# A second place for the attention scores of the last local batch, one bank fewer under gated chunk 5, and new lists of turns

**Trace summary.** How to read it: one execution, slowest core, us unless ns; L and a number is a source line. 1 busy time by engine, 2 the same in 40 slices (tenths; PEclk the granted TensorE clock), 3 DMA queues, 4 the chain that set the end, 5 groups by cost and what they waited for, 6 DMA issues and landing times.

```text
span 427.6 us, 10503 instructions; the slowest of 8 cores (421.3 to 427.6 us)
## 1 busy us (share of the span) xinstructions
PE 390.6 (91%) x3789; PEld 276.9 (65%) x3789; DVE 335.2 (78%) x764; ACT 297.4 (70%) x605; POOL 186.9 (44%) x289
## 2 busy tenths in 40 slices
PE   6599788999997999999989899998999999989897
PEld 5445344457885677665545577776768687768687
DVE  4778789985137584979998889999899898965675
ACT  1318586884325475776678779899899999978742
POOL 6277551200001031222386959572939491841022
PEclk9869899999999999999999989999999999999999
DMA  6555222500001212123001070101010101010000
GB/s 163 124 128 143 69 63 59 138 4 2 1 0 24 54 23 57 33 73 109 3 3 28 2 205 16 33 2 40 15 27 2 41 2 39 2 40 15 2 14 25
DMA packets 26946, 19.43 MB, mean 45 GB/s; under 512 B 4208, under 2 KB 23664, under 8 KB 26896
## 3 DMA queue, kind: packets, MB, share of 16 engines
q1 hardware_dynamic: 24304, 17.59, 16.3%
q10 hardware_dynamic: 2592, 1.18, 1.1%
HBM read 8.60 MB, written 0.52 MB: 21 GB/s over the span
## 4 chain that ended last, share of the span: by engine, by line
PE 45%; DVE 13%; POOL 11%; issue 11%; ACT 10%; SPq 5%; DMA 4%; POOLq 0%; DVEq 0%; ACTq 0%
PE psum L85 17%; POOL local_qk L1539 5%; PE psum L593 4%; POOL local_rlength L1551 4%; DVE attention_row_max L631 4%; SPq L290 4%; ACT local_prob_q L1491 3%; PE psum L576 3%; PE psum L546 3%; PE psum L1961 2%; PE psum L1297 2%; PE psum L356 1%; PE psum L1272 1%; PE psum L881 1%; PE psum L1318 1%
## 5 line engine op out<-in xcount | busy, mean ns | idle before, releaser
L631 DVE TENSOR_REDUCE attention_row_max<-psum 128x2 f32<-128x512 f32 x128 | 81.8, 683 | 19.3 <-PE psum L546 18.2
L675 ACT ACTIVATE attention_prob<-psum 128x512 f32<-128x512 f32 x128 | 71.7, 598 | 27.0 <-PE psum L576 25.2
L1539 POOL TENSOR_TENSOR local_qk<-local_terms 128x256 f32<-128x256 f32 x64 | 46.3, 745 | 28.1 <-DVE local_terms L1363 28.0
L1551 POOL TENSOR_TENSOR local_rlength<-local_length_held,base_minus_half 128x8 f32<-128x8 f32 x32 | 53.4, 1670 | 2.7
L1491 ACT ACTIVATE local_prob_q<-psum,local_bias,local_rlength 128x128 f32<-128x128 f32 x128 | 48.3, 464 | 4.2 <-DVE local_bias L1398 4.0
L85 PE MATMUL psum<-local_w_qkv_parts,local_shifted_parts 128*128 128x512 f32 x144 | 45.4, 425 | 3.8 <-DVE local_terms L1363 1.4
L85 PE MATMUL psum<-network_hid,network_h_parts 128*128 128x512 f32 x192 | 47.2, 399 | 0.0
L576 PE MATMUL psum<-attention_q_stack,attention_k_stack 64*128 64x256 bf16 x256 | 41.0, 279 | 5.0 <-ACT attention_prob L675 2.1
L546 PE MATMUL psum<-attention_k_stack,attention_q_stack 64*128 64x256 bf16 x256 | 40.4, 285 | 4.3 <-DMA attention_k_stack<-attention_qk_part 1.9
L1363 DVE TENSOR_TENSOR local_terms<-psum,local_rotary 128x512 f32<-128x512 f32 x64 | 40.9, 681 | 1.0 <-ACT local_squares L1450 0.9
L85 PEld LDWEIGHTS psum<-network_hid,network_h_parts 128*128 128x128 f32 x192 | 35.1, 188 | 9.6 <-issue 1.7
(11 more groups left out here) (230 smaller groups left out, 957.1 us busy)
## 6 DMA issues: line engine op xcount, KB each, us to landing
attention_q_stack<-attention_qk_part SPq DMA_DIRECT2D x48, 64.0 KB, 2.0
attention_k_stack<-attention_qk_part SPq DMA_DIRECT2D x30, 64.0 KB, 2.0
local_v_middle<-local_v SPq DMA_DIRECT2D x12, 132.0 KB, 2.3
local_w_qkv<-in_local_w_qkv SPq DMA_DIRECT2D x2, 768.0 KB, 6.5
attention_k_stack<-attention_qk_part ACTq DMA_DIRECT2D x18, 64.0 KB, 2.3
network_whole<-in_ffn_h SPq DMA_DIRECT2D x1, 1024.0 KB, 7.9
network_hid<-in_ffn_h SPq DMA_DIRECT2D x1, 1024.0 KB, 7.2
gated_w<-in_gated_w SPq DMA_DIRECT2D x2, 384.0 KB, 4.5
```

The source lines that it names most:

```text
L631: self.nc.vector.tensor_reduce(self.row_max[m % 2][:, :, 2 * u + e], self.scores_q[e], AX.X, ALU.max).then_inc(self.max_found, 1)
L675: self.nc.scalar.activation(self.prob[u % 4][:, e, :, :], self.scores_k[e], ACT.Exp, scale=float(HD) ** -0.5).then_inc(self.exp_done, 1)
L1539: nc.gpsimd.tensor_tensor(to[:, :, e, :], own[:, :, e, :], other[:, :, 1 - e, :], ALU.add).then_inc(self.added, 1)
L1551: nc.gpsimd.tensor_tensor(self.rlength[m % T_RING][:, use, :], self.length2_held[:, use, :], self.consts["minus_half"][:, 0:LHEADS], ALU.p ...
```

**Old kernel.**

| | before |
|---|---|
| time, median of 3 | 428.29 us |
| profiled execution, its own time | 429.45 us |
| its span on the slowest core (core 0) | 427.6 us |
| spans of the other cores | 421.3 to 424.4 us |
| granted TensorE clock, core 0; the others | 0.976; 0.980 to 0.988 |
| TensorE matmul busy | 390.6 us (91%) |
| VectorE busy | 335.2 us (78%) |
| ScalarE busy | 297.4 us (70%) |
| GpSimd busy | 186.9 us (44%) |

**Reference program.**

```python
x = _layernorm(x + _L0_attn_ref(x, ...))   # 16 heads of 8, rotary, full softmax over 256
x = _layernorm(x + _L0_ffn_ref(x, ...))    # 128 -> 512, SiLU gate, two GELU layers of 512, -> 128
x = _layernorm(x + _L1_attn_ref(x, ...))   # 16 heads of 8, full softmax, biases
x = _layernorm(x + _L1_ffn_ref(x, ...))    # two layers of:

def _layer(x, wqkv, qs, ksc, wo, lg, lb, w1, b1, w2, b2):
    h = shift_token(x)
    q, k, v = jnp.split(h @ wqkv, 3, axis=-1)          # 8 heads of 64
    q, k = l2norm(q) * qs, l2norm(k) * ksc
    q, k = rotary_xpos(q, k)
    x = x + local_attention(q, k, v) @ wo              # window of 64, own block and the one before
    h = layernorm(shift_token(x)) * lg + lb
    a, g = jnp.split(h @ w1 + b1, 2, axis=-1)          # 341 each
    return x + (a * gelu(g)) @ w2 + b2
```

**Modification.** In the last batch the scores of pairs 1 and 3 go to banks 6 and 7 instead of 2 and 3. For them TensorE takes both banks, and for pair 2 it waits for the exponentials of pair 0 instead of those of pair 1. Gated chunk 5 changes from banks 7 and 6 to bank 5, with bank 7 under its first block of hidden units only (`up1` of the seven places t, z, up0, up1, up2, out, y is the fourth), and the last place of chunk 4 moves from bank 5 to 7. All five lists in `ORDERS` are new, from the first stage on.

```diff
-        self.scores = psum[:, BANK * 2:BANK * 4].rearrange("p (e n) -> p e n", e=2)[:, :, 0:SEQ]
+        pair_of_banks = lambda i: psum[:, BANK * i:BANK * (i + 2)].rearrange("p (e n) -> p e n", e=2)[:, :, 0:SEQ]
+        self.score_places = [pair_of_banks(2), pair_of_banks(6)]
...
+    def scores(self, m, pair):
+
+        return self.score_places[m == LAST and pair % 2]
...
         for m in self.batches(layer):
             for pair in range(PAIRS):
-                at_least(pe, self.exp_done, PAIRS * m + pair)
+                if m == LAST and pair % 2:
+                    for bank in self.qkv_banks:
+                        bank.take(pe, (self.exp_done, PAIRS * m + pair + 1))
+                elif m == LAST and pair == 2:
+                    pe.wait_ge(self.exp_done, PAIRS * m + 1)
+                else:
+                    at_least(pe, self.exp_done, PAIRS * m + pair)
...
-               4: (5, 5, 5, 7, 5, 7, 5),
-               5: (7, 7, 7, 6, 7, 6, 7),
+               4: (5, 5, 5, 7, 5, 7, 7),
+               5: (5, 5, 5, 7, 5, 5, 5),
```

The places that read the scores (maximum and exponentials) call `self.scores(m, pair)` likewise. The last lines of ScalarE's list, where `score1` is the exponentials of one pair, `gated5` in its order is the normed input, Gelu 0, Gelu 1, Gelu 2, and two roundings, and `weigh1` a copy out of PSUM:

```diff
-        "turns1 2, score1 1, weigh1 1, turns1 1, gated5 1, weigh1 1, score1 1, weigh1 1, gated5 1, turns1 1, weigh1 "
-        "1, gated5 1, weigh1 1, gated5 1, score1 1, gated5 2, score1 1, weigh1 2, score1 1, weigh1 2, gated6 1, "
-        "weigh1 1, gated6 5, gated7 8"),
...
+        "score1 1, turns1 1, weigh1 1, turns1 1, score1 1, weigh1 1, turns1 1, gated5 1, weigh1 1, score1 1, weigh1 "
+        "1, turns1 1, gated5 1, weigh1 2, score1 1, gated5 2, score1 1, gated5 1, weigh1 1, gated6 1, gated5 1, "
+        "score1 1, weigh1 4, gated6 5, gated7 8"),
```

The end of TensorE's list:

```diff
-        "turns1 1, weigh1 1, score1 1, gated5 1, weigh1 3, turns1 1, gated5 1, score1 1, weigh1 2, gated5 1, weigh1 "
-        "1, gated5 1, weigh1 1, gated6 1, score1 1, weigh1 2, gated6 1, score1 1, weigh1 2, gated5 1, weigh1 3, busy2 "
-        "1, gated5 1, weigh1 1, busy2 1, weigh1 1, gated6 1, weigh1 2, gated7 1, gated6 2, busy2 2, gated7 1, busy2 "
...
+        "turns1 1, gated5 1, weigh1 2, turns1 1, score1 1, weigh1 1, gated5 1, gated4 1, weigh1 3, turns1 1, gated5 "
+        "1, weigh1 2, score1 1, weigh1 2, gated6 1, gated5 1, score1 1, gated5 1, score1 1, weigh1 1, gated6 1, "
+        "weigh1 3, gated5 1, weigh1 3, gated5 1, weigh1 1, busy2 4, weigh1 1, gated6 1, weigh1 1, gated6 1, gated7 1, "
```

More of the change, by code:

```diff
@@ L1231, in score @@
         def score(m, pair):
-            q, k, to = self.q_t[m % T_RING][:, pair, :], self.k_t[m % T_RING][:, pair, :], self.scores
+            q, k, to = self.q_t[m % T_RING][:, pair, :], self.k_t[m % T_RING][:, pair, :], self.scores(m, pair)
             for e, side in QUARTERS:
@@ L1392, in score_vector @@
                 minus_max = self.minus_max[pair % 2][:, :, :]
-                nc.vector.tensor_reduce(minus_max, self.scores.rearrange("p e (t k) -> p e t k", t=2),
+                nc.vector.tensor_reduce(minus_max, self.scores(m, pair).rearrange("p e (t k) -> p e t k", t=2),
                                         AX.X, ALU.max, negate=True).then_inc(self.max_found, 1)
@@ L1491, in score_scalar @@
                         exp = nc.scalar.activation(self.prob_q[pair % PROB_Q_RING][:, e, tile, :],
-                                                   self.scores[:, e, P * tile:P * tile + P], ACT.Exp,
+                                                   self.scores(m, pair)[:, e, P * tile:P * tile + P], ACT.Exp,
                                                    bias=self.bias[pair][:, e, tile:tile + 1],
```

**Outcome.** New time over old: 1.0119, so slower.

| | before | after |
|---|---|---|
| time, median of 4 | 428.45 us | 434.27 us (434.13 to 434.71) |
| ratio, 95% interval | | 1.0119 (1.0091 to 1.0147) |
| profiled execution, its own time | 429.45 us | 434.71 us |
| its span on the slowest core | 427.6 us (core 0) | 432.9 us (core 2) |

What follows compares the result with a forecast made beforehand. The prediction took one chain of waits in the last local batch, priced on ScalarE, as the bound. From 428.3 us, plus 0.5 us for pair 3, minus 1 us returned behind it, it got 427.8 us, range 425.3 to 430.4 us.

Steps and rivals of the forecast that it cites:

- A second place for the scores: Last local batch: pairs no longer wait for each other's banks, ScalarE's two gaps of 1.8 us close; 2.1 us gainable.
- Two more table loads: Last batch, ScalarE: chunk 5's three Gelus no longer stand together, so two more loads of 1.28 us each, 2.6 us.
- ScalarE's sum: Last batch, ScalarE: 2.6 us more work against 2.1 us of idle time, so pair 3 about 0.5 us later.
- Chunk 6 and pair 1 come earlier: Last batch, behind pair 3: earlier work on chunk 6 and pair 1 should return about 1 us.
- The lists of the earlier stages: Stages before the last batch: new lists move with no bound seen; given no time, only a wider range.
- The way to slower: Last batch: both loads fall whole onto the chain, gaps stay half open, 1.6 us more, 429.9 us; slower had 0.31.

**Why the prediction was wrong.**

The prediction was 427.8 us (425.3 to 430.4) with 0.31 for slower; measured were 434.27 us, 1.0119 times the time before (1.0091 to 1.0147). The main cause is the new end of the lists with its banks, in the last batch: from the end of the exponentials of that batch's first pair of heads (pair 0, from whose end the stretches below are counted) to the end of the program every core took 4.0 us more, 41.9 instead of 37.9, and three cores 43.0. With the new lists up to that point and the old end with its old banks, it took 37.9 to 38.0 us again, and the kernel 1.0022 times the time before (0.9987 to 1.0056).

Within these 4.0 us the largest single delay is that of pair 2, whose exponentials ended 3.5 us later, with those of pair 3 3.4 us later behind them. They stand on ScalarE's list behind the Gelus of gated chunk 5, and ScalarE stood idle for 2.48 us before the third Gelu: its matmuls go to bank 5, which chunk 6's shifted input held until VectorE had normalised it, and the second block's matmuls stand behind that same shift on TensorE's list. With the two blocks in banks of their own and earlier on TensorE's list, pair 2's exponentials came 2.3 us sooner; with just two places of chunks 5 and 6 taken out of bank 5, 1.4 us sooner, and the end 1.5 us sooner.

- **A second place for the scores could give 3.6 us, of which 2.1 us of idle ScalarE time can be gained.** Wrong. With the second place, nearly the old lists and free banks for chunk 5, the stretch from pair 0 to the end took 37.8 us instead of 37.9, and the kernel 0.9984 times (0.9963 to 1.0006) the time before. The chain of waits named pair 1's exponentials as what released pair 2's scores, and the prediction took all of ScalarE's idle time for the price of that wait. TensorE's own row has the price: it had stood idle for 0.33 us before those scores (397.53 us, before the change), and before pair 3's scores for none, as it works its list in order and came to them only then. Even the 0.33 us weren't gained: pair 1's scores now waited 0.47 us for a gated chunk in bank 7, and TensorE's work behind them came later.
- **Two more table loads, 2.6 us of ScalarE's time.** Counted right, 607 instructions instead of 605, but not the loss. With one Gelu replaced by the identity, and so two loads fewer, pairs 2 and 3 stayed exactly where they were, 14.6 and 18.0 us after pair 0, and the end at 43.0 us, as on the three cores whose clock had cost them time after the change: the saved time became idle time on ScalarE.
- **ScalarE's sum, 2.6 us more work against 2.1 us idle, says +0.5 us for pair 3.** This is the step that failed: measured +3.4 us. It added up ScalarE's own work against its idle time and took for granted that the inputs of each step would be there. The diff had the rest in view: chunk 5 left banks 7 and 6 for 5 and 7, and every name in that line has another user in this stretch. The prediction didn't ask who leaves bank 5 last before each of chunk 5's blocks, in the order of TensorE's new list. In ScalarE's four microseconds from 396 us it was busy 2.29 us after the change and 2.80 before. The sum also named two moves that it did not add, a copy of 0.6 us behind pair 3 and two activations of chunk 6, of 0.6 us each, ahead of it: 0.6 us more, still far from 3.4.
- **Chunk 6 and pair 1 come earlier, which returns about 1 us behind pair 3.** Half right. Pair 1's exponentials came 1.2 us sooner, and from the last output of the local attention to the end the program took 2.5 us less, as two of chunk 6's blocks, 1.7 us of TensorE's work, were done by then. But from pair 3 to that output it took 3.1 us more: these same blocks stand inside the last output projection now, and TensorE has the transposes of three pairs still to do. The net behind pair 3 was a loss of 0.6 us, and of 1.1 us more on the cores that the clock cost time.
- **The lists of the earlier stages: nothing, but width.** Held, within the interval of the run with the old end.
- **The way to slower, 429.9 us by the loads.** The sign was right, the mechanism wrong, and the size a third of the loss.

How the 4.0 us divide is shown in part. Taking two places out of bank 5 gives back 1.5 us, and this is a clean test. Moving the two blocks as well gives back 1.7 us (40.1 to 40.3 us instead of 41.9), but puts a wait of its own on TensorE, 2.77 us before the transposes of pair 1, so the true share of the blocks at the end may be larger. What is left, at most 2.3 us, lies in the order of the new ends of the lists by elimination, since with the old end nothing was lost. The traces name two candidates. Pair 2's bias comes behind chunk 6's normalisation on VectorE: with the blocks moved, the exponentials of pair 2 waited 0.43 us for it, behind all table loads, and were still 1.2 us later than before. And the transposes of pairs 1 to 3 all stand behind pair 3's scores. Neither order was undone alone, so that they are the rest is argued, not shown. The last 1.1 us, on some cores only, go with the clock.

The Trainium skill's page "ScalarE: Activation LUTs", section "What ACT_TABLE_LOAD costs", puts a switch of tables at 1.28 us for the load and about 2.66 us with a drain. The trace agrees with the first: a load from 390.87 to 392.15 us. It shows no drain around it: the copy ahead of it ended at 390.85 and the Gelu started at 392.16, so here a switch took 1.3 us.

**What to carry to other kernels.**

Removing a wait is worth the distance to the next thing that the same step waits for, and where engines work in order that is often the step ahead of it in the list: look up how long the waiting engine itself stood idle (here 0.33 us) before the wait is priced, and not how long another engine further down the chain did (here 1.8 us). When a buffer moves to another bank, write down for each of its uses who held the bank last in the new order, and when that one lets go; a busy-time sum of one engine can't see this. The same holds for an experiment that moves buffers: look for the waits that it adds, as here 2.77 us, before its result is taken for the whole of a cause. Judge a late change from a point that every core passes just before it: before the change the stretch behind that point was the same to 0.1 us on all eight cores, while the spans differed by 6.3 us.

**What the runs showed of the hardware.**

The clock can fall late in the program. With the old end none of 24 traced cores (before, new early lists alone, second place alone) was at the lower level behind pair 0, until the closing microseconds; with the new end 7 of 8 were, for 3.4 or 6.8 us, starting between 393.9 and 405.5 us; with two places taken out of bank 5, 3 of 8; with one Gelu replaced or with the two blocks moved, with or without the two places, all 8. On the slowest core TensorE had been busy 2.31 of the four microseconds from 396 us, against 2.70 before the change. That alone doesn't decide: core 7 of the same execution had been busy 2.33 of the four microseconds at the same point (391 to 395 us) and kept the upper level.

What a fall costs depends on what it falls upon. On core 0 3.4 us at the lower level from 393.9 us on cost nothing (41.9 us from pair 0 to the end, as on core 7 with none): TensorE was busy all through them, and the idle time that followed, before the transposes of pair 2, was 0.43 us instead of 1.98. From 405.5 us on, 15.6 us after pair 0 and so behind that idle time, 3.4 us cost core 2 1.1 us.

In the first 40 us the same program gets quite different clocks on different cores, and that goes with most of the spread between them. After the change, TensorE was at the lower level for 6.8 us in this stretch on cores 0 and 5, which reached pair 0 at 382.6 and 383.8 us, and for 23.9 us on cores 2 and 4, which reached it at 389.9 and 389.1. Core 0 and then core 4, 20 to 40 us (columns as above, the granted clock third from the right):

```profile
20.00:40.00 20.00, 18.02 (x142) 9.35 (x142) 18.18 (x29) 10.54 (x22) 16.55 (x24) 1.00 0.48 145
```

```profile
20.00:40.00 20.00, 19.29 (x86) 9.94 (x88) 14.20 (x22) 5.82 (x12) 11.67 (x16) 0.60 0.46 132
```

Core 4 did 86 matmuls in this stretch, core 0 142. Across the two versions, though, the latest core reached pair 0 at 389.9 us instead of 389.6.
